# A graph attention layer on one core: register loads moved to other points of a macro's program, and the order of TensorE's and ScalarE's slots changed

## The chip, the cores and the metric

The kernel runs on one core of a Trainium2 chip. The metric is the device time of one execution in microseconds (us); smaller is better. Engines are named TensorE (PE, with PEld for its weight loads), VectorE (DVE), ScalarE (ACT), GpSimd (POOL) and SyncE (SP). Each engine has a sequencer that reads the engine's program in order, works on registers, waits for semaphores and hands the work on; in the rows its own instructions carry a q behind the engine's name.

## The reference

6250 nodes with 128 features, 100,000 edges sorted by destination, 8 heads of 16.

```
hf = x @ W_fc;  el, er = per-head dot products of hf with attn_l, attn_r
e  = leaky_relu(el[src] + er[dst], 0.2)
m  = segment_max(e, dst);  ex = exp(e - m[dst]);  denom = segment_sum(ex, dst)
gat  = segment_sum(ex / denom[dst] * hf[src], dst) + bias
esum = segment_sum(edge_attr @ W_e + b_e, dst)
out = layernorm(x + gat + hf / (indeg + 1) + esum / max(indeg, 1))
```

## The kernel before, in words

The edges lie in 782 tiles of 128, the nodes in 49 blocks of 128. A column is a pair of a tile and a block that it touches; there are 832 of them, taken as 52 macros of 16 columns. The maxima, exponents and sums of a macro are made one after the other by all the engines, and the macros follow each other with the largest score so far carried from one to the next.

The five engines have programs of their own, ordered by hand and tied by semaphores:

- GpSimd gathers, tile by tile, the 128 source rows of a tile into the ring `G` of 64 tiles (line 475). Every eight tiles it waits until the products have used the place. After every fourth tile it raises `quarters_landed` (line 468).
- SyncE loads the edge features into `rows`, two macros ahead at most.
- ScalarE, in its `slot(u)`: `nodes` for the macro (line 769), then it waits for VectorE's `fd` and makes `fac` (line 794), then `take_el(u + 1)`, which loads 16 places from `gtab`, waits for `quarters_landed`, copies `el_now` (line 775), waits for TensorE's transpose and writes `startS` (line 778). Then one half of `ST`, the exponents (lines 783 and 784), the other half of `ST`, and `S` widened to float32 (line 788).
- VectorE, in its `slot(u)`: node maxima from `absent` (line 1054) to the node parts (line 1082), `carry`, `fz`, `fl` and `fd` (1085 to 1092), the add of the sums of macro u - 1 into `acc` (line 1002), the scan of the runs of u + 1 (line 1019), `zz` to `zd` (1101 to 1117), the 16 products (line 1135), masks, the one-hot `Sb` of u + 2 (line 994) and `start_rep` (line 989).
- TensorE, in its `slot(u)`: the sums of macro u - 1 (`sums`, lines 596 and 601), the transposes of `start_rep` and `el_now` of u + 1 (lines 615 and 617), the edge values of u (`to_edges`, line 579, into `ps_t`), the transposes of the runs and of `Sb` of u + 1 (lines 621 and 629), and the maxima of u + 1 (`maxima_to_nodes`, line 579, into `ps_f`). In the last slot, where nothing begins, `to_edges` stands ahead of the sums of macro 50.

Which block, tile or place of `G` a column has is known only at run time. `columns` (line 345) loads 16 or 17 such numbers from a table in SBUF into registers of one engine with one instruction, `TENSOR_LOAD`: `ks` (from `ktab`) and `gs` (from `gtab`) on VectorE, `ks` and `gs` on ScalarE, `banks` (from `btab`, 17 words a macro) on TensorE. The load is done by the sequencer, which goes on when it is finished. Of the 52 slots, 48 stand in a hardware loop of two slots a turn (lines 668, 809 and 1166), which ends in a jump back.

In the program before, `banks` is loaded at the head of `sums`; VectorE's `ks` at the head of its slot; its `gs` between the wait for the exponents and the first product.

Of the kernel before, what the change touches and what calls it, by code (L numbers as in the profile page):

```python
# [22 lines left out]
ENG = mybir.EngineType  # L23
# [32 lines left out]
def gat_layer(nc, x, src, dst, ef, w_fc, attn_l, attn_r, bias, w_e, b_e, out):  # L56
    N, D = x.shape
    H, DH = attn_l.shape
# [4 lines left out]
    MC = 16  # L63
    COLS = ET + NT + (-(ET + NT)) % MC
    NM = COLS // MC
    NB = -(-COLS // P)
    CP = NB * P
    KD = NT
    RING = 2
# [22 lines left out]
    with ExitStack() as ctx:  # L92
# [18 lines left out]
        er_tab = er_parts[:, 0, :]  # L111
# [11 lines left out]
        ktab = sb("ktab", [1, CP], I32)  # L123
        ttab = sb("ttab", [1, CP], I32)

        btab = sb("btab", [1, CP // MC * (MC + 1)], I32)
# [216 lines left out]
        def columns(engine, table, m, n, most, pitch=MC):  # L343

            return nc.values_load_multi_w_load_instructions(  # L345
                table[0:1, bass.ds(m * pitch, n)], engines=(engine,), min_val=0, max_val=most,
                skip_runtime_bounds_check_because="the tables are counts that end at the shapes' numbers of tiles")[1]
# [161 lines left out]
        def _(pe):  # L509
# [69 lines left out]
                    last = nc.tensor.matmul(o, one_hot, part, start=s == 0, stop=s == 2)  # L579
                return last  # L580

            def sums(m, r, round_m):


                banks = columns(ENG.PE, btab, m, MC + 1, 1, MC + 1)
                pe.wait_ge(ef_loaded[r], round_m)
                pe.wait_ge(onehots_widened, m + 1)
                pe.wait_ge(weight_columns_ready, m + 1)
                pe.wait_ge(sums_added, m * MC + 1)
                with pe.If(banks[MC] < 1):  # L590
                    for c in range(MC):
                        if c % QC == 0:
                            pe.wait_ge(products_ready, m * MC + (c + QC))
                        if c == 0:

                            nc.tensor.matmul(ps_main[1][:, 0:ROW], zeros_b[:, 0:P], zeros_b[:, 0:ROW], start=True,  # L596
                                             stop=False, skip_group_check=True)
                            o = ps_main[0][:, 0:ROW]
                        else:
                            o = ps_pair[:, bass.ds(banks[c] * BANK, ROW)]  # L600
                        nc.tensor.matmul(o, S[:, r, c, :], rows[:, r, c, 0:ROW], start=c == 0, stop=True,  # L601
                                         skip_group_check=True).then_inc(columns_summed, 1)
                with pe.Else():
                    for c in range(MC):
                        if c % QC == 0:
                            pe.wait_ge(products_ready, m * MC + (c + QC))
                        if c > 0:
                            pe.wait_ge(sums_added, m * MC + (c + 1))
                        nc.tensor.matmul(ps_main[0][:, 0:ROW], S[:, r, c, :], rows[:, r, c, 0:ROW],
                                         start=True, stop=True, skip_group_check=True).then_inc(columns_summed, 1)  # L610

            def turn_el(m, r):

                pe.wait_ge(starts_laid, m + 1)
                nc.tensor.transpose(start_t, start_rep[:, :, :].rearrange("p c h -> p (c h)"), ident[:, :])
                pe.wait_ge(el_taken, m + 1)
                nc.tensor.transpose(el_t, el_now[:, r, :, :].rearrange("p c h -> p (c h)"), ident[:, :]).then_inc(el_turned, 1)  # L617
# [15 lines left out]
            def maxima_to_nodes(m, r):  # L633
                pe.wait_ge(run_parts_ready, m + 1)
                for c in range(MC):
                    last = exact(mu[:, c * (H + 1):(c + 1) * (H + 1)], Sb[:, r, c, :],
                                 [top(V[:, c, s, :]) for s in range(3)])
                last.then_inc(maxima_at_nodes, 1)

            def to_edges(m):  # L640

                pe.wait_ge(turned_onehots_placed, m * 2 + 4)
                pe.wait_ge(er_staged, m * MC + MC)
                pe.wait_ge(node_parts_ready, m + 1)
                for c in range(MC):
                    last = exact(edge_v[:, c, :], ST[:, c, :], [top(nodes3[:, s, :, :])[:, :, c] for s in range(3)])
                last.then_inc(node_values_at_edges, 1)

            def slot(u, rn, rm, round_m, begin):

                if not begin:
                    to_edges(u)
                if rm is not None:
                    sums(u - 1, rm, round_m)
                if begin:
                    turn_el(u + 1, rn)
                    to_edges(u)
                if begin:
                    turn_runs(u + 1)
                    turn_S(u + 1, rn)  # L660
                    maxima_to_nodes(u + 1, rn)

            turn_el(0, 0)
            turn_S(0, 0)
            turn_runs(0)
            maxima_to_nodes(0, 0)
            slot(0, 1, None, None, True)
            with pe.Fori(0, LOOPS) as i:
                for j in range(RING):
                    slot(i * RING + (1 + j), j, j, i * G16 + G16, True)  # L670
            for u in range(LOOPS * RING + 1, NM):
                slot(u, (u + 1) % RING, (u - 1) % RING, ((u - 1) // RING + 1) * G16, u + 1 < NM)
            sums(NM - 1, (NM - 1) % RING, ((NM - 1) // RING + 1) * G16)


            pe.wait_ge(biases_loaded, 48)
# [36 lines left out]
        def _(act):  # L713
# [44 lines left out]
            def place_ST(m, h):  # L758
                if h == 0:
                    act.wait_ge(node_values_at_edges, m + 1)  # L760
                act.wait_ge(onehots_turned, m * 2 + h + 1)
                nc.scalar.activation(ST[:, h * (MC // 2):(h + 1) * (MC // 2), :].rearrange("p c n -> p (c n)"),  # L762
                                     ps_st[h][:, :].bitcast(BF16), ACT.Copy).then_inc(turned_onehots_placed, 1)

            def stage_er(m):

                ks = columns(ENG.Activation, ktab, m, MC, KD)
                for c in range(MC):
                    nc.scalar.activation(nodes3[:, :, H:2 * H, c], er_parts[:, :, bass.ds(ks[c] * H, H)], ACT.Copy).then_inc(er_staged, 1)  # L769

            def take_el(m, r):
                gs = columns(ENG.Activation, gtab, m, MC, GMAX)
                act.wait_ge(quarters_landed, act.value_load(dtab[0:1, bass.ds(m, 1)], min_val=1, max_val=NQ))  # L773
                for c in range(MC):
                    last = nc.scalar.activation(el_now[:, r, c, :], G[:, bass.ds(gs[c] + D, H)], ACT.Copy)  # L775
                last.then_inc(el_taken, 1)
                act.wait_ge(el_turned, m + 1)
                nc.scalar.activation(startS[:, :], start_t, ACT.Copy).then_inc(starts_placed, 1)  # L778

# [10 lines left out]
            def slot(u, r, rn, begin):  # L790

                stage_er(u)
                act.wait_ge(fac_exponent_ready, u + 1)
                nc.scalar.activation(fac[:, :], fd[:, :], ACT.Exp).then_inc(fac_ready, 1)  # L794
                if begin:
                    take_el(u + 1, rn)
                    place_ST(u + 1, 0)
                weights(u, r)
                if begin:
                    place_ST(u + 1, 1)  # L800
                    widen(u + 1, rn)

            act.sem_inc(node_values_at_edges, 1)
            take_el(0, 0)
            place_ST(0, 0)
            place_ST(0, 1)
            widen(0, 0)
# [47 lines left out]
        def _(dve):  # L855
# [185 lines left out]
            def slot(u, r, main, begin, ahead):  # L1041


                if main:
                    ks = columns(ENG.DVE, ktab, u - 1, MC + 1, KD)
                else:
                    ks = columns(ENG.DVE, ktab, u, 1, KD)
                k0 = ks[-1]
                soft = Chain(dve, soft_steps, u * SOFT)

                er_k0 = er_tab[:, bass.ds(k0 * H, H)]
                mu_v = mu.rearrange("p (c w) -> p c w", w=H + 1)
                dve.wait_ge(maxima_at_nodes, u + 1)
                soft.done(nc.vector.tensor_scalar(absent[:, :], mu_v[:, :, H:H + 1].rearrange("p c o -> p (c o)"),
# [28 lines left out]
                                        ALU.subtract).then_inc(node_parts_ready, 1)  # L1083

                soft.done(nc.vector.tensor_copy(carry[:, :], MH[:, :, MC - 1]))
                soft.done(nc.vector.tensor_tensor(fz[:, 0, :], m_old[:, :], er_k0, ALU.add))
                soft.done(nc.vector.tensor_tensor(fz[:, 1, :], MH[:, :, 0], er_k0, ALU.add))
                soft.after()
# [1 line left out]
                                                         op0=ALU.mult, op1=ALU.max))  # L1090
                soft.after()
                nc.vector.tensor_tensor(fd[:, :], fl[:, 0, :], fl[:, 1, :], ALU.subtract).then_inc(fac_exponent_ready, 1)  # L1092
                if main and begin:
                    add_in(u - 1, ks)
                if begin:
# [34 lines left out]
                    rescale()  # L1130

                dve.wait_ge(edge_weights_ready, u + 1)
                gs = columns(ENG.DVE, gtab, u, MC, GMAX)
                for c in range(MC):
                    nc.vector.tensor_tensor(rows[:, r, c, HF:EX].rearrange("p (h d) -> p h d", d=DH),  # L1135
                                            G[:, bass.ds(gs[c], D)].rearrange("p (h d) -> p h d", d=DH),
# [144 lines left out]
```

## Time and profile before

| | |
|---|---|
| median of 3 runs | 1184.51 us (1183.19 to 1185.69) |
| the profiled execution | 1182.8 us, its span 1181.0 us |
| TensorE's mean granted clock in it | 0.784 |
| busy: PE, PEld | 804.2 us (68%), 677.3 us (57%) |
| busy: DVE, ACT, POOL | 745.4 (63%), 503.4 (43%), 792.4 (67%) |
| DMA | 108 GB/s over the span |

The span goes from the first instruction to the last. Busy time does not hold the sequencers' own instructions, so a register load shows as idle time of its engine. The first 66 us of the span build the tables, and from 1098 us on the nodes are finished; the macros lie between.

### The profile page before, as it was taken

What the parts mean: (1) busy time and instruction counts of PE and PEld (TensorE: products, weight loads), DVE (VectorE), ACT (ScalarE), POOL (GpSimd) and SP (SyncE); (2) the same over time, 40 slices, a digit from 0 to 9 for tenths busy, and PEclk for the clock granted to TensorE, in tenths of its full rate; (3) what the DMA queues carried; (4) which work ended last, traced back from release to release, by engine and by line L of the source; (5) the groups of instructions that cost most, each with busy time, mean ns of one, the idle gap of its engine ahead of it and who ended that gap; (6) DMA issues with size and microseconds to landing.
All of it is one profiled execution on the core that took longest, in us unless ns stands there. A gap on an engine that the chain in (4) does not pass through costs nothing.

```text
span 1181.0 us, 32765 instructions
## 1 busy us (share of the span) xinstructions
PE 804.2 (68%) x8240; PEld 677.3 (57%) x8241; DVE 745.4 (63%) x2673; ACT 503.4 (43%) x2248; POOL 792.4 (67%) x825
## 2 busy tenths in 40 slices
PE   6236777676767767776777676777676767775663
PEld 6225666565656655555566555656565656564663
DVE  5637565757575756575657565666665666664794
ACT  4244444444434343435343535353535353532276
POOL 3577777777777777777777777767777767700461
PEclk9657877786878877878788778787886777887897
DMA  7533434343434444444344444444443434422153
GB/s 211 142 76 94 128 100 120 95 125 95 124 96 124 115 105 102 120 102 118 98 122 111 109 102 118 105 109 108 110 121 99 107 103 105 111 64 74 32 144 89
DMA packets 179776, 127.91 MB, mean 108 GB/s; under 512 B 27702, under 2 KB 166998, under 8 KB 179622
## 3 DMA queue, kind: packets, MB, share of 16 engines
q1 hardware_dynamic: 151206, 70.01, 21.1%
q0 software_dynamic: 25248, 54.96, 20.2%
q10 hardware_dynamic: 3168, 1.57, 0.5%
q14 instruction: 141, 1.16, 0.3%
q8 instruction: 13, 0.21, 0.1%
HBM read 119.83 MB, written 6.60 MB: 107 GB/s over the span
## 4 chain that ended last, share of the span: by engine, by line
DVE 31%; PE 21%; issue 18%; DVEq 9%; ACT 8%; ACTq 5%; POOL 5%; DMA 2%; SPq 0%; POOLq 0%
PE ps_pair L601 9%; DVE rows L1135 8%; DVEq L345 7%; PE ps_t L579 6%; DVE Sb L994 5%; POOL G L475 5%; ACT el_now L775 3%; ACTq L345 3%; ACT ST L762 3%; ACTq L773 2%; PE ps_st L629 2%; DVEq L1135 1%; DVE upmax L1065 1%; DVE MH L1069 1%; DVE muH L1059 1%
## 5 line engine op out<-in xcount | busy, mean ns | idle before, releaser
L475 POOL DMA_INDIRECT G<-node_table,srcT x782 | 744.4, 952 | 263.2 <-issue 228.5
L601 PE MATMUL ps_pair<-rows,S 128*128 128x265 f32 x1664 | 481.2, 458 | 0.0
L601 PEld LDWEIGHTS ps_pair<-rows,S 128*128 128x128 f32 x1664 | 383.6, 234 | 85.2
L1135 DVE TENSOR_TENSOR rows<-G,ps_e 128x128 f32<-128x128 f32 x832 | 171.4, 280 | 85.5 <-issue 85.5
L794 ACT ACTIVATE fac<-fd 128x8 f32<-128x8 f32 x52 | 10.8, 209 | 361.7 <-DVE fd L1092 361.7
L762 ACT ACTIVATE ST<-ps_st 128x1024 bf16<-128x1024 bf16 x104 | 105.5, 1016 | 100.7 <-PE ps_st L629 97.0
L596 PE MATMUL ps_pair<-zeros_b 128*128 128x265 bf16 x52 | 19.6, 378 | 187.6 <-DVE rows L1135 166.4
L775 ACT ACTIVATE el_now<-G 128x8 f32 x832 | 95.8, 201 | 116.3 <-issue 63.8
L1002 DVE TENSOR_TENSOR acc<-acc,ps_pair 128x265 f32 x104 | 44.9, 431 | 150.2 <-PE ps_pair L601 140.5
L994 DVE TENSOR_TENSOR Sb<-ps_e,dlocT 128x2048 bf16<-128x2048 f32 x52 | 118.5, 2280 | 0.0
L596 PEld LDWEIGHTS ps_pair<-zeros_b 128*128 128x128 bf16 x52 | 5.3, 103 | 192.5 <-DVE rows L1135 190.7
L769 ACT ACTIVATE nodes<-er_parts 128x24 f32 x832 | 99.4, 231 | 0.0
L788 ACT ACTIVATE S<-Sb 128x2048 f32<-128x2048 bf16 x52 | 98.9, 1902 | 0.0
L617 PE MATMUL ps_x<-ident,el_now 128*128 128x128 f32 x52 | 17.7, 341 | 108.3 <-ACT el_now L775 108.2
L579 PE MATMUL ps_t<-nodes,ST 128*128 128x16 bf16 x2496 | 81.1, 191 | 7.5 <-DVE nodes L1082 7.5
L579 PE MATMUL ps_f<-V,Sb 128*128 128x9 bf16 x2496 | 73.2, 169 | 18.9 <-DVE V L1038 18.9
L579 PEld LDWEIGHTS ps_f<-V,Sb 128*128 128x128 bf16 x2496 | 69.7, 99 | 26.1 <-DVE V L1038 26.0
L579 PEld LDWEIGHTS ps_t<-nodes,ST 128*128 128x128 bf16 x2496 | 76.3, 100 | 13.5 <-issue 7.7
L617 PEld LDWEIGHTS ps_x<-ident,el_now 128*128 128x128 f32 x52 | 7.5, 144 | 124.5 <-ACT el_now L775 124.0
L1019 DVE TENSOR_TENSOR_SCAN runmax<-startS,ps_x 128x128 f32<-128x128 f32 x52 | 21.8, 419 | 77.8 <-ACT startS L778 74.3
L629 PE MATMUL ps_st<-ident_b,Sb 128*128 128x128 bf16 x832 | 68.4, 247 | 0.0
L629 PEld LDWEIGHTS ps_st<-ident_b,Sb 128*128 128x128 bf16 x832 | 64.6, 115 | 1.2
(201 smaller groups left out, 853.4 us busy)
## 6 DMA issues: line engine op xcount, KB each, us to landing
rows<-edge_attr SPq DMA_DIRECT2D x832, 64.0 KB
G<-node_table,srcT POOLq DMA_INDIRECT x782
node_table<-acc SPq DMA_DIRECT2D x12, 272.0 KB
G<-x SPq DMA_DIRECT2D x6, 448.0 KB, 4.6
G<-node_table SPq DMA_DIRECT2D x6, 448.0 KB, 5.5
out<-S SPq DMA_DIRECT2D x6, 448.0 KB, 3.3
acc<-x ACTq DMA_DIRECT2D x6, 256.0 KB, 7.2
acc<-x SPq DMA_DIRECT2D x6, 256.0 KB, 6.7
```

The source lines that it names most:

```text
L345: return nc.values_load_multi_w_load_instructions(table[0:1, bass.ds(m * pitch, n)], engines=(engine,), min_val=0, max_val=most, skip_runt ...
L475: nc.gpsimd.indirect_dma_start(out=G[:, t % GR * TW:(t % GR + 1) * TW], out_offset=None, in_=node_table[:, :], in_offset=bass.IndirectOffs ...
L579: last = nc.tensor.matmul(o, one_hot, part, start=s == 0, stop=s == 2)
L601: nc.tensor.matmul(o, S[:, r, c, :], rows[:, r, c, 0:ROW], start=c == 0, stop=True, skip_group_check=True).then_inc(columns_summed, 1)
L629: last = nc.tensor.transpose(ps_st[h][:, :].bitcast(BF16)[:, a * P:(a + 1) * P], Sb[:, r, h * (MC // 2) + a, :], ident_b[:, :])
L762: nc.scalar.activation(ST[:, h * (MC // 2):(h + 1) * (MC // 2), :].rearrange("p c n -> p (c n)"), ps_st[h][:, :].bitcast(BF16), ACT.Copy). ...
L769: nc.scalar.activation(nodes3[:, :, H:2 * H, c], er_parts[:, :, bass.ds(ks[c] * H, H)], ACT.Copy).then_inc(er_staged, 1)
L775: last = nc.scalar.activation(el_now[:, r, c, :], G[:, bass.ds(gs[c] + D, H)], ACT.Copy)
L788: nc.scalar.activation(S[:, r, :, :], Sb[:, r, :, :], ACT.Copy).then_inc(onehots_widened, 1)
L994: nc.vector.tensor_tensor(Sb[:, r, :, :], iota_p.unsqueeze(1).to_broadcast([P, MC, P]), dlocT[:, bass.ds(m * MC, MC)].unsqueeze(2).to_broa ...
L1002: return nc.vector.tensor_tensor(a, a, ps_main[bank_][:, 0:ROW], ALU.add)
L1135: nc.vector.tensor_tensor(rows[:, r, c, HF:EX].rearrange("p (h d) -> p h d", d=DH), G[:, bass.ds(gs[c], D)].rearrange("p (h d) -> p h d", ...
```

## The change

`banks` is loaded by a function of its own, `bank_values`, at the head of TensorE's slot. The slot itself is cut at another point: it begins with `banks` and `to_edges(u)` and goes over the runs, `Sb` and maxima of u + 1 to the sums of u and the transposes of u + 2. In the loop the order of the matmuls stays as it was; only the load and the jump's place in it differ. At the end the sums of macro 50 now stand ahead of `to_edges(51)`. On ScalarE `take_el(u + 1)` stands ahead of the wait for `fd`, and its last part, `startS`, is a function of its own behind `fac`. On VectorE `ks` is loaded between `carry` and `fz`, and `gs` behind `fd`, ahead of the add.

```diff
-            def sums(m, r, round_m):
-                banks = columns(ENG.PE, btab, m, MC + 1, 1, MC + 1)
+            def bank_values(m):
+                return columns(ENG.PE, btab, m, MC + 1, 1, MC + 1)
+            def sums(m, r, round_m, banks):
                 pe.wait_ge(ef_loaded[r], round_m)
...
-            def slot(u, rn, rm, round_m, begin):
-                if not begin:
-                    to_edges(u)
-                if rm is not None:
-                    sums(u - 1, rm, round_m)
-                if begin:
-                    turn_el(u + 1, rn)
-                    to_edges(u)
+            def slot(u, r, rn, round_u, begin, ahead):
+                banks = bank_values(u)
+                to_edges(u)
                 if begin:
                     turn_runs(u + 1)
                     turn_S(u + 1, rn)
                     maxima_to_nodes(u + 1, rn)
+                sums(u, r, round_u, banks)
+                if ahead:
+                    turn_el(u + 2, r)
...
                 last.then_inc(el_taken, 1)
+            def place_starts(m):
                 act.wait_ge(el_turned, m + 1)
                 nc.scalar.activation(startS[:, :], start_t, ACT.Copy).then_inc(starts_placed, 1)
...
                 stage_er(u)
+                if begin:
+                    take_el(u + 1, rn)
                 act.wait_ge(fac_exponent_ready, u + 1)
                 nc.scalar.activation(fac[:, :], fd[:, :], ACT.Exp).then_inc(fac_ready, 1)
                 if begin:
-                    take_el(u + 1, rn)
+                    place_starts(u + 1)
                     place_ST(u + 1, 0)
...
-                if main:
-                    ks = columns(ENG.DVE, ktab, u - 1, MC + 1, KD)
-                else:
-                    ks = columns(ENG.DVE, ktab, u, 1, KD)
-                k0 = ks[-1]
...
                 soft.done(nc.vector.tensor_copy(carry[:, :], MH[:, :, MC - 1]))
+                if main:
+                    ks = columns(ENG.DVE, ktab, u - 1, MC + 1, KD)
+                else:
+                    ks = columns(ENG.DVE, ktab, u, 1, KD)
+                k0 = ks[-1]
...
                 nc.vector.tensor_tensor(fd[:, :], fl[:, 0, :], fl[:, 1, :], ALU.subtract).then_inc(fac_exponent_ready, 1)
+                gs = columns(ENG.DVE, gtab, u, MC, GMAX)
                 if main and begin:
                     add_in(u - 1, ks)
...
                 dve.wait_ge(edge_weights_ready, u + 1)
-                gs = columns(ENG.DVE, gtab, u, MC, GMAX)
                 for c in range(MC):
```

## Rows read from the trace of the kernel before

**Rows 1.** The page, the chain that ended last: shares of the span by engine.
```profile
DVE 31%; PE 21%; issue 18%; DVEq 9%; ACT 8%; ACTq 5%; POOL 5%; DMA 2%; SPq 0%; POOLq 0%
```
**Rows 2.** Instructions on `absent`: ns min/median/max, first and last start in us.
```profile
L1054 DVE TENSOR_SCALAR absent<-ps_f x52: 160/174/192, 69.5 to 1070.0; 128x16 f32<-128x16 f32 x52
```
**Rows 3.** GpSimd's on `G`, the same columns; then idle until: us, times.
```profile
L475 POOL DMA_INDIRECT G<-node_table,srcT x782: 942/947/1307, 39.5 to 1031.6; - x196
...
  issue: 228.5, 742
  DVE rows L1135: 15.6, 24
```
**Rows 4.** Timeline, VectorE, 604 to 645: start, us, instruction, [idle before <-releaser].
```profile
606.19 0.17 DVE L1054 TENSOR_SCALAR absent<-ps_f 128x16 f32<-128x16 f32 x1 [1.05 <-issue]
...
609.90 0.17 DVE L1092 TENSOR_TENSOR fd<-fl 128x8 f32<-128x8 f32 x1
613.66 1.01 DVE L1002 TENSOR_TENSOR acc<-acc,ps_pair 128x265 f32 x2 [3.60 <-PE ps_pair L601]
...
619.05 3.25 DVE L1135 TENSOR_TENSOR rows<-G,ps_e 128x128 f32<-128x128 f32 x16 [1.47 <-issue]
...
624.93 0.19 DVE L1054 TENSOR_SCALAR absent<-ps_f 128x16 f32<-128x16 f32 x1
```
**Rows 5.** Timeline, ScalarE, 604 to 626.
```profile
610.10 0.21 ACT L794 ACTIVATE fac<-fd 128x8 f32<-128x8 f32 x1 [7.79 <-DVE fd L1092]
611.96 1.81 ACT L775 ACTIVATE el_now<-G 128x8 f32 x16 [1.65 <-issue]
...
620.45 1.91 ACT L769 ACTIVATE nodes<-er_parts 128x24 f32 x16
```
**Rows 6.** Timeline, TensorE's matmuls, 604 to 626.
```profile
603.42 10.10 PE L601 MATMUL ps_pair<-rows,S 128*128 128x265 f32 x32
...
614.11 1.56 PE L579 MATMUL ps_t<-nodes,ST 128*128 128x16 bf16 x48
...
617.22 1.38 PE L579 MATMUL ps_f<-V,Sb 128*128 128x9 bf16 x48 [0.51 <-DVE V L1038]
622.66 0.40 PE L596 MATMUL ps_pair<-zeros_b 128*128 128x265 bf16 x1 [4.07 <-DVE rows L1135]
```
**Rows 7.** Instructions of line 345, the register loads, whole span.
```profile
L345 DVEq TENSOR_LOAD <-ktab x53: 561/1357/1371, 66.9 to 1090.3; - x53
...
L345 DVEq TENSOR_LOAD <-gtab x52: 1108/1120/1136, 87.7 to 1076.4; - x52
L345 PEldq TENSOR_LOAD <-btab x52: 1361/4036/4060, 88.0 to 1084.5; - x52
```
**Rows 8.** Line 345 on TensorE, 555 to 717.
```profile
L345 PEldq TENSOR_LOAD <-btab x9: 1361/4036/4045, 558.9 to 715.2; - x9
```
**Rows 9.** Line 345, 617 to 640.
```profile
L345 PEldq TENSOR_LOAD <-btab x2: 1364/2704/4045, 618.1 to 637.3; - x2
```
**Rows 10.** Line 614, head of `turn_el` on TensorE's sequencer, 604 to 614.
```profile
L614 PEldq ALU_OP  x1: 32/32/32, 609.6 to 609.6; - x1
```
**Rows 11.** Line 668, the jump of TensorE's loop, 595 to 600.
```profile
L668 PEldq COMPARE_BRANCH  x1: 221/221/221, 598.1 to 598.1; - x1
L668 PEldq FUSED_REGOPS  x1: 68/68/68, 598.3 to 598.3; - x1
```
**Rows 12.** Line 1166, the jump of VectorE's loop, 600 to 606.
```profile
L1166 DVEq COMPARE_BRANCH  x1: 63/63/63, 601.8 to 601.8; - x1
L1166 DVEq FUSED_REGOPS  x1: 85/85/85, 604.6 to 604.6; - x1
```
**Rows 13.** Windows: length, busy us (xcount) by engine, PEclk, DMA share, GB/s.
```profile
603.22:609.10 5.88, 5.88 (x15) 4.57 (x16) 4.50 (x11) 0.00 (x0) 4.36 (x6) 0.51 0.31 75
```
**Rows 14.** Timeline, TensorE's matmuls, 1058 to 1100.
```profile
1061.32 1.56 PE L579 MATMUL ps_t<-nodes,ST 128*128 128x16 bf16 x48
...
1073.24 1.54 PE L579 MATMUL ps_t<-nodes,ST 128*128 128x16 bf16 x48 [7.49 <-DVE nodes L1082]
...
1089.96 7.32 PE L601 MATMUL ps_pair<-rows,S 128*128 128x265 f32 x32
```
**Rows 15.** Line 468, GpSimd's counter of quarters landed, 1015 to 1040.
```profile
L468 POOLq EVENT_SEMAPHORE  x5: 17/17/17, 1016.4 to 1034.8; - x5
```

More of the change, by code:

```diff
@@ L666, in _ @@
             maxima_to_nodes(0, 0)
-            slot(0, 1, None, None, True)
+            turn_el(1, 1)
+            slot(0, 0, 1, G16, True, True)
             with pe.Fori(0, LOOPS) as i:
                 for j in range(RING):
-                    slot(i * RING + (1 + j), j, j, i * G16 + G16, True)
+                    slot(i * RING + (1 + j), (1 + j) % RING, j, i * G16 + (1 + (1 + j) // RING) * G16, True, True)
             for u in range(LOOPS * RING + 1, NM):
-                slot(u, (u + 1) % RING, (u - 1) % RING, ((u - 1) // RING + 1) * G16, u + 1 < NM)
-            sums(NM - 1, (NM - 1) % RING, ((NM - 1) // RING + 1) * G16)
+                slot(u, u % RING, (u + 1) % RING, (u // RING + 1) * G16, u + 1 < NM, u + 2 < NM)
             pe.wait_ge(biases_loaded, 48)
@@ L804, in _ @@
             take_el(0, 0)
+            place_starts(0)
             place_ST(0, 0)
@@ L1041, in slot @@
             def slot(u, r, main, begin, ahead):
-                if main:
-                    ks = columns(ENG.DVE, ktab, u - 1, MC + 1, KD)
-                else:
-                    ks = columns(ENG.DVE, ktab, u, 1, KD)
-                k0 = ks[-1]
                 soft = Chain(dve, soft_steps, u * SOFT)
-                er_k0 = er_tab[:, bass.ds(k0 * H, H)]
                 mu_v = mu.rearrange("p (c w) -> p c w", w=H + 1)
@@ L1085, in slot @@
                 soft.done(nc.vector.tensor_copy(carry[:, :], MH[:, :, MC - 1]))
+                if main:
[3 more added lines that the diff above has]
+                k0 = ks[-1]
+                er_k0 = er_tab[:, bass.ds(k0 * H, H)]
                 soft.done(nc.vector.tensor_tensor(fz[:, 0, :], m_old[:, :], er_k0, ALU.add))
```

## The prediction

> **What bounds the kernel now.** I read the page first. GpSimd is busy 792 us of 1181, TensorE 804, VectorE 745; no engine is full, and the chain that ended last is a mixture with 18% of "issue" and 14% in the register code of VectorE and ScalarE [rows 1]. So the question is the lap of one macro, not a busy share. VectorE's `absent` runs once per macro, 52 times from 69.5 to 1070.0 us: 1000.5 / 51 = 19.62 us a lap [rows 2].
>
> Second, GpSimd's gathers. Each takes 0.947 us and the next starts 228.5 / 742 = 0.31 later, 1.255 us apart [rows 3]; 782 gathers over 52 macros are 15.04 a macro, **18.87 us a lap**. They start at 39.5 and the last at 1031.6, and only 24 of their gaps are ended by VectorE's products (the ring of 64 tiles is full): 15.6 us, less the ordinary 24 x 0.31, is 8.2 us of real waiting [rows 3]. So GpSimd is already within 0.8 us a lap of being the bound. It is the floor under any gain in the macros.
>
> Third, what holds the lap at 19.62. Take the macro whose edge matmuls start at 614.11. VectorE: `absent` 606.19, `fd` ends 610.06, then 3.60 idle until the sums end and the add at 613.66, products 619.05 to 622.30, `Sb`, next `absent` 624.93 [rows 4]. ScalarE waits 7.79 us for `fd`, then 1.65 in its register loads, and takes `el_now` 611.96 to 613.77 [rows 5]. TensorE: sums 603.42 to 613.5, transposes, edges at 614.11, maxima done at 618.60, then 4.07 idle, sums at 622.66 [rows 6]. Two rings close almost together: `fd` -> `el_now` -> transpose -> edges -> exponent -> products -> `absent` -> `fd`, and TensorE's own.
>
> Fourth, the loads (L345). One `TENSOR_LOAD` of 16 or 17 words takes 1.12 and 1.36 us on VectorE, and on TensorE a median of 4.04, 1.36 at least [rows 7]. Of nine consecutive ones, from 558.9 to 715.2, the median is 4.04 and the shortest 1.361 [rows 8]: the first, the fifth and the ninth are the short ones. In 617 to 640 the two are 4.045, at 618.1, and 1.364, at 637.3 [rows 9]. One in four is short: the table steps by 17 words a macro, and every fourth macro begins where ScalarE's and VectorE's 16-word steps always begin. The change moves the load, not its address, so the price stays 0.75 x 4.04 + 0.25 x 1.36 = 3.37 us a macro. TensorE's idle 4.07 is put down to VectorE's products, but four products, 0.2 apart, are done at 619.9; the load from 618.1 lasts to 622.2, and the sums start 0.5 later. The load is the true releaser.
>
> **The change part by part.**
>
> *TensorE's load leaves the gap before the sums.* Sums can start when the maxima are issued (618.6) and the fourth product is done. Products start 1.12 earlier (below), so the fourth ends near 618.7 and the sums start near 619.1: 3.6 us earlier after the edges in a macro with a long load, about 1.5 in one with a short load. Edges to sums falls from 8.55 to 5.0.
>
> *It goes between the transposes and the edges.* What hides it is that TensorE's sequencer is ahead of its array: at 609.6 it was already at line 614, behind the sums [rows 10], which end at 613.5 and whose last pass starts some 0.4 before [rows 6]: 3.5 us ahead. If `el_now` is there, the load starts about 0.7 after that and ends 4.04 later, near 614.3, 0.5 to 0.9 after the transposes. If `el_now` is late, the sequencer stands at the transpose and the whole 4.04 lies before the edges. Bounds per macro: 0 and 4.04 + 0.55. I take the first where TensorE is the late one and the second where the gathers are, since the gathers then have room to lose.
>
> *The loop's jump on TensorE* moves with it: from the jump at 598.1 to the next instruction at 598.3 is 0.28 us [rows 11], every second macro, hidden as the load is; it costs 0.28 at most at the new place. On VectorE the same jump takes from 601.8 to 604.6, 2.8 us [rows 12]. If TensorE's were that dear at its new place, 2.5 more would fall on every second macro. The Trainium skill (Runtime: NRT & Kernel Launch, Instruction fetch mechanics) says a taken branch whose target is outside the two pages held must fetch them, and gives TensorE the larger instruction memory; by that rule TensorE's 0.28 stays 0.28 wherever the jump stands. The traces' two prices agree with it.
>
> *VectorE's `ks` load* leaves the slot's start, where after the jump it lay between `start_rep` and `absent`: 1.05 idle [rows 4], about every second macro, 0.5 us a macro gone; elsewhere `Sb` covered it. It now stands between `carry` and `fz`: `fd` comes 1.36 later. *The `gs` load* (1.12) leaves the path exponent -> products, and stands after `fd`, in the 3.60 idle. Both fit there only while that idle lasts. VectorE's own lap with no waiting for sums: 18.74 (606.19 to 624.93) - 3.60 - 1.12 + 1.36 + 1.12 = **16.5 us**.
>
> *ScalarE* takes `el_now` before waiting for `fd`. After its `nodes` (620.45 to 622.36 [rows 5]) and 1.65 of loads it could start near 624 instead of 630.7: nothing waits for `fd` there any more. `startS` stands behind `fac` now, so the scan waits for `fd` + 0.5; that is inside VectorE's 16.5, which has two loads after `fd`.
>
> *TensorE's lap*: edges to sums 5.0, sums 9.1 to 10.1, 0.75 for transposes, 0.6 of load left over: 15.5 to 16.5. With nothing hidden 5.0 + 9.6 + 0.4 + 3.4 + 0.7 = 19.1. The sums are slow at first: in 603.22 to 609.10 the granted clock is 0.51 (near the 1.2 GHz level) and 15 passes fit [rows 13], 0.4 us each; the 32 of the last sums, after little idle, take 7.32 [rows 14], 0.23 each, near the 2.4 GHz level. The idle ahead of the sums goes, and I expect the slow stretch to fall on the edges' small matmuls in part. I count no gain for it, only in the low end.
>
> So VectorE 16.5, TensorE about 16.5 (19.1 at worst), GpSimd 18.87: **the gathers become the bound** and the gain in the macros is what GpSimd waited, plus the lag built up behind it.
>
> *The sum.* GpSimd's last gather ends 8.2 earlier than 1031.6 + 0.95 = 1032.55, at 1024.3. The last step of its quarter counter is at 1034.8 before [rows 15], hence 1026.6 after. Macro 50 needs the step three before (steps are four gathers, 5.0 us, apart, the last one nearer), about 1013.6. Then 0.1 + 1.8 for `el_now`, 0.1, a load of 4.04 and 0.6: edges of macro 49 at 1020.2. Those of macro 50 follow a VectorE lap of 16.5 later: 1036.7, where they were at 1061.32 [rows 14]: **-24.6**.
>
> *The end.* Before, the last slot ran its edges (1073.24) before the sums of macro 50, so those and the last sums end at 1097.28, 36.0 after 1061.32 [rows 14]. After, sums 50 stand ahead of them: start +5.0, end +14.1, edges 51 at +15.4, exponent +18.2, products +18.7 to +21.9, two adds to +23.1, last sums +23.4 to +30.8: **-5.2**.
>
> Sum: -29.8 on the profiled execution's 1182.8 (span 1181.0): 1153.0. The median of the runs shown, 1184.5, lies 1.7 above it: 1154.7, and I say **1155**.
>
> **The rivals.**
>
> A. *The load is not hidden and TensorE holds the lap at 19.1 or more* (long wait at `el_now`, or a dearer jump, 2.5 / 2 = 1.2 more). For it: the sequencer stands at each late `el_now`. Against: then `el_now` stops being late and the sequencer gets ahead again. At 19.1, 0.5 x 48 = 24 of lag remains to be had at most, at 19.6 none; with the end's 5: 1165 to 1180. I put it at 1172.
>
> B. *Slower*: TensorE's clock. The idle moves in front of edges, small matmuls which may not raise it, and the sums then run at the lower level longer. A pass costs 5.88 / 15 = 0.39 or a little more instead of 0.23. From sums of 10.4 on, with the load unhidden, the lap passes 19.62; eight passes more at the low level (sums of 11.2 us) give 20.7, + 1.1 x 48 - 5 = +48: 1232. For it: right after the idle before the sums the clock is 0.51 [rows 13]. The Trainium skill (TensorE: Matmul & The Clock Gate) warns of gaps between bursts in the same sense; the rows agree that the clock falls in a gap. Against: the gap isn't longer than now.
>
> C. *Nothing moves*: a `columns` load doesn't leave its place or VectorE's 33 numbers at once must be copied, and what is won before the sums is lost before the edges: 1184. The rows show no such copying now.
>
> D. *GpSimd is no floor*, the gathers' 0.30 gap shrinks: nothing in rows 3 says so; the time would go by laps of 16.5, but no gather ends before 1024, so it is 1147 at the least.
>
> **How the numbers follow.** Forecast 0.74 (own range 1148 to 1164), A 0.15, B 0.04, C 0.05, D 0.02. The range 1147 to 1173 takes in D and half of A. About 0.2% (2.4 us) is what can be told from no change: faster 0.90, same 0.05 (C and A's end), slower 0.05.
>
> **What would show it.** `absent` 18.9 us apart on average, gathers with hardly a gap ended by VectorE's products and the last one ending near 1024; `fac` no longer waiting 361.7 us for `fd`, `el_now` waiting for GpSimd's count instead; TensorE's idle before L596 down from 4 to under 1 us, and idle before the edges instead; products right behind the exponent, 0.5 after it; the last slot's sums 50 before edges 51. Wrong would be: a lap of 19.6 with TensorE's load between `el_now` and the edges on the chain each time (A), or sums over 10.4 us (B).

## The result, and the profile after

| | before | after |
|---|---|---|
| median of 4 runs | 1183.93 us (1183.19 to 1185.69) | **1146.34 us** (1145.34 to 1147.07) |
| ratio | | **0.968**, 95% interval 0.9663 to 0.9697 |
| profiled execution, its span | 1182.8, 1181.0 us | 1146.6, 1144.8 us |
| mean granted TensorE clock | 0.784 | 0.771 |

The kernel is 3.2% faster, 37.6 us at the medians and 36.2 between the profiled executions. The forecast was 1155 with a range of 1147 to 1173: the right side and the right mechanism, but 0.7 us below the range. Busy times changed little (VectorE 745.4 to 748.4, GpSimd 792.4 to 790.9, TensorE 804.2 to 820.2). What changed is the chain that ended last: before it was a mixture without GpSimd's gathers in front [rows 1], now they carry it. The page of the changed kernel, the chain by engine:

```profile
POOL 41%; issue 30%; DVE 10%; PE 9%; DMA 3%; POOLq 3%; ACT 3%; DVEq 2%; SPq 0%; ACTq 0%
```

Most of the 30% of "issue" belongs to GpSimd as well. The instructions on `G` and on `absent` (ns min/median/max, first and last start; then what ended the idle time, us and times), against [rows 2, 3]:

```profile
L475 POOL DMA_INDIRECT G<-node_table,srcT x782: 940/944/1085, 38.4 to 1017.4; - x196
...
  issue: 233.5, 766
  DMA node_table<-acc: 12.5, 1
  DMA G<-node_table,srcT: 2.4, 8
  DVE rows L1139: 2.1, 7
...
L1052 DVE TENSOR_SCALAR absent<-ps_f x52: 160/176/189, 68.2 to 1037.8; 128x16 f32<-128x16 f32 x52
```

The gathers run from 38.4 to 1017.4 with seven gaps ended by the products instead of 24, and those of ordinary length. 979.0 / 781 = 1.2535 us apart, x 15.04 = 18.85 us a macro. `absent` is now 969.6 / 51 = 19.01 us apart. The waits of the changed kernel: engine, line, what it waited for; us in total, times, longest:

```profile
POOL G L475 <- issue: 233.5, 766, 0.3
ACT el_now L774 <- POOLq L468: 222.7, 43, 23.9
...
PE ps_t L579 <- issue: 155.6, 48, 4.6
...
ACT fac L797 <- DVE fd L1096: 60.2, 27, 4.4
```

ScalarE's `el_now` waits for GpSimd's count of landed quarters, 43 times of 52, and `fac` waits 60.2 us for `fd` instead of 361.7. TensorE's edges wait 155.6 us for "issue": that is its register load, now in front of them. One macro and the start of the next, the timeline of TensorE's matmuls, 595 to 615, against [rows 6], and the load of the next macro:

```profile
598.55 1.54 PE L579 MATMUL ps_t<-nodes,ST 128*128 128x16 bf16 x48 [4.55 <-issue]
599.93 0.46 PE L622 MATMUL ps_f<-ident,runmax 128*128 128x128 f32 x1
600.17 1.91 PE L630 MATMUL ps_st<-ident_b,Sb 128*128 128x128 bf16 x16
601.88 1.47 PE L579 MATMUL ps_f<-V,Sb 128*128 128x9 bf16 x48
603.61 0.40 PE L597 MATMUL ps_pair<-zeros_b 128*128 128x265 bf16 x1 [0.26 <-DVE rows L1139]
603.81 8.84 PE L602 MATMUL ps_pair<-rows,S 128*128 128x265 f32 x32
612.49 0.27 PE L616 MATMUL ps_x<-ident,start_rep 128*128 128x128 f32 x1
612.60 0.27 PE L618 MATMUL ps_x<-ident,el_now 128*128 128x128 f32 x1
612.71 1.55 PE L579 MATMUL ps_t<-nodes,ST 128*128 128x16 bf16 x48
```

```profile
L345 PEldq TENSOR_LOAD <-btab x1: 1366/1366/1366, 609.8 to 609.8; - x1
```

Edges to sums is 5.06 us where it was 8.55; the wait of 4.07 before the sums is 0.26, and a wait of 4.55 stands before the edges. In the next macro the edges follow the transposes with no gap, but its load is one of the short ones: 1.37 us from 609.8, over before the sums end at 612.65. Only short loads leave no gap at all in this trace; what is left of a long one when the sequencer is ahead shows further down.

### The profile page after: what moved, and what is told of

Its sections match the earlier page's. It is cut to its first block, busy times and chain, and to the rows that moved or that the text cites. A ratio compares the mean times of both kernels' runs of the same rounds, so it can differ in the third digit from the quotient of the medians.

```text
span 1144.8 us, 32741 instructions
## 1 busy us (share of the span) xinstructions
PE 820.2 (72%) x8240; PEld 696.9 (61%) x8241; DVE 748.4 (65%) x2673; ACT 496.6 (43%) x2248; POOL 790.9 (69%) x825
## 4 chain that ended last, share of the span: by engine, by line
POOL 41%; issue 30%; DVE 10%; PE 9%; DMA 3%; POOLq 3%; ACT 3%; DVEq 2%; SPq 0%; ACTq 0%
POOL G L475 41%; PE ps_pair L602 3%; POOLq L473 3%; DVE rows L1139 2%; PE ps_t L579 1%; DMA G<-node_table,srcT 1%; DVE Sb L998 1%; DVE rows L1214 1%; ACT ST L761 1%; PE ps_st L630 1%; DVEq L345 1%; DMA attn_b<-attn_r 1%; ACT el_now L774 1%; PE ps_pair L527 1%; DMA G<-node_table 1%
## 5 line engine op out<-in xcount | busy, mean ns | idle before, releaser
L475 POOL DMA_INDIRECT G<-node_table,srcT x782 | 741.9, 949 | 250.6 <-issue 233.5
L602 PE MATMUL ps_pair<-rows,S 128*128 128x265 f32 x1664 | 475.9, 454 | 0.0
L579 PE MATMUL ps_t<-nodes,ST 128*128 128x16 bf16 x2496 | 80.6, 190 | 155.6 <-issue 155.6
L1106 DVE TENSOR_TENSOR zz<-el_now,ps_t 128x128 f32<-128x128 f32 x52 | 14.7, 282 | 123.2 <-PE ps_t L579 103.0
L630 PE MATMUL ps_st<-ident_b,Sb 128*128 128x128 bf16 x832 | 91.0, 296 | 0.0
L630 PEld LDWEIGHTS ps_st<-ident_b,Sb 128*128 128x128 bf16 x832 | 85.8, 142 | 2.4
L579 PEld LDWEIGHTS ps_f<-V,Sb 128*128 128x128 bf16 x2496 | 74.4, 105 | 9.0 <-DVE V L1042 7.7
L579 PE MATMUL ps_f<-V,Sb 128*128 128x9 bf16 x2496 | 76.0, 170 | 5.1 <-DVE V L1042 4.6
L1090 DVE TENSOR_TENSOR fz<-m_old,er_parts 128x8 f32<-128x8 f32 x52 | 8.7, 167 | 62.0 <-issue 62.0
L493 POOL TENSOR_TENSOR rows<-be_b,S 128x896 f32<-128x896 f32 x7 | 12.7, 1808 | 47.3 <-DVE S L1192 47.3
```

Source lines behind the costliest of these rows:

```text
L475: nc.gpsimd.indirect_dma_start(out=G[:, t % GR * TW:(t % GR + 1) * TW], out_offset=None, in_=node_table[:, :], in_offset=bass.IndirectOffs ...
L630: last = nc.tensor.transpose(ps_st[h][:, :].bitcast(BF16)[:, a * P:(a + 1) * P], Sb[:, r, h * (MC // 2) + a, :], ident_b[:, :])
```

## The experiments

Twelve kernels were run in three sets of four, each set on one chip with the kernel before beside it: first single parts of the change and a table laid out anew, then the change without each part, then gathers left out and the last slot. The kernel before had medians of 1181.55, 1186.77 and 1184.73 us in the three sets, 0.4% apart, so each ratio is to its own set's kernel, and kernels of different sets can't be told apart more finely than that. The kernels with one gather in four left out compute from stale rows.

**ScalarE's part alone** (`take_el` ahead of the wait for `fd`, `startS` behind `fac`).

```diff
                 stage_er(u)
+                if begin:
+                    take_el(u + 1, rn)
                 act.wait_ge(fac_exponent_ready, u + 1)
                 nc.scalar.activation(fac[:, :], fd[:, :], ACT.Exp).then_inc(fac_ready, 1)
                 if begin:
-                    take_el(u + 1, rn)
+                    place_starts(u + 1)
```

> ScalarE's part alone on the kernel before. Theory (one ring through fd -> el_now is cut, the other through the load ahead of the sums stays, and GpSimd's gathers are the floor at 18.85 us a lap): TensorE's ring is 8.55 + 9.6 + 0.6 = 18.8 us with a long load and 16.7 with a short one, so the lap falls close to GpSimd's; without the last slot's new order: 1152 to 1162 us. Rival (TensorE's load is what counts, el_now isn't): 1178 to 1186.

1150.41 us, ratio 0.9739 (0.9723 to 0.9755): a little below the range. This part alone takes off 31.1 us, where the whole change took 37.6. Its waits:

```profile
ACT el_now L775 <- POOLq L468: 402.5, 50, 24.0
POOL G L475 <- issue: 233.1, 764, 0.5
PEld ps_pair L596 <- DVE rows L1140: 190.6, 51, 4.8
```

`el_now` waits for GpSimd 50 times; TensorE's wait before the sums (its load) is as long as before, 190.6 us for 190.7, and costs next to nothing: the gathers are the later ones.

**TensorE's part alone** (`banks` ahead of the edges, the slot cut anew).

```diff
             def slot(u, r, rn, round_u, begin, ahead):
+                banks = bank_values(u)
+                to_edges(u)
...
+                sums(u, r, round_u, banks)
```

> TensorE's part alone. Theory: el_now still comes after fd, so the sequencer stands at the transpose and the load's 3.4 us (mean) lie whole between el_now and the edges, in a ring of 19.3 us: lap 22.5, + 3.2 x 48 = some +150, less 5 at the end: 1310 to 1345 us. Rival (the sequencer's lead hides the load whatever else happens): 1165 to 1185.

1379.71 us, ratio 1.168 (1.166 to 1.1699): **198 us slower**, on the theory's side and 35 us beyond its range. Its `absent` and its waits:

```profile
L1053 DVE TENSOR_SCALAR absent<-ps_f x52: 160/174/193, 67.6 to 1269.4; 128x16 f32<-128x16 f32 x52
```

```profile
PE ps_x L618 <- ACT el_now L774: 202.4, 52, 19.3
...
PE ps_t L579 <- issue: 185.2, 52, 4.6
```

1201.8 / 51 = 23.6 us a lap. TensorE's sequencer waits for `el_now` 52 times of 52, so it is never ahead, and the load follows each time. Why the lap is 23.6 and not the 22.5 of the theory was not taken apart. The lead that rows 10 showed exists only if nothing in front of the load waits.

**VectorE's part alone** (`ks` behind `carry`, `gs` behind `fd`).

```diff
                 soft.done(nc.vector.tensor_copy(carry[:, :], MH[:, :, MC - 1]))
+                    ks = columns(ENG.DVE, ktab, u - 1, MC + 1, KD)
...
+                gs = columns(ENG.DVE, gtab, u, MC, GMAX)
...
                 dve.wait_ge(edge_weights_ready, u + 1)
-                gs = columns(ENG.DVE, gtab, u, MC, GMAX)
```

> VectorE's part alone. Theory: the ring through fd gets 1.36 longer (ks ahead of fd) and 1.12 + 0.5 shorter (gs out of the way of the products, ks no longer behind the jump): 0.26 a lap less, 12 us: 1168 to 1178 us. Rival (the gs load leaves the path and ks is hidden, as the edit looks): 1.6 a lap less, down to GpSimd's floor: 1150 to 1160.

1159.18 us, ratio 0.9815 (0.9799 to 0.9831): below the theory's range and inside the rival's. `absent`, and the wait for the `ks` load at its new place:

```profile
L1048 DVE TENSOR_SCALAR absent<-ps_f x52: 155/164/189, 68.1 to 1045.8; 128x16 f32<-128x16 f32 x52
```

```profile
DVE fz L1086 <- issue: 61.3, 52, 1.3
```

977.7 / 51 = 19.17 us a lap, 0.45 less than 19.62, where the theory had 0.26 and the rival 1.6. The theory's mechanism is the nearer one, and the waits show which of its terms were off: `ks` costs 61.3 / 52 = 1.18 us before `fz` and not 1.36; the products' wait for "issue" fell from 85.5 us to 6.5, with 12.3 us of waiting for the exponents in its place, so `gs` out of the way is worth some 66.7 / 52 = 1.28 and not 1.12; the third, the jump's 26.9 us of "issue" before `absent`, is gone as put (0.5 a macro). GpSimd's gathers run from 38.4 to 1018.5 us here: hardly later than with the whole change, so this part alone nearly ends GpSimd's waiting too.

**The kernel before, `btab` at 20 words a macro.**

```diff
+    BP = 20
-        btab = sb("btab", [1, CP // MC * (MC + 1)], I32)
+        btab = sb("btab", [1, CP // MC * BP], I32)
-                banks = columns(ENG.PE, btab, m, MC + 1, 1, MC + 1)
+                banks = columns(ENG.PE, btab, m, MC + 1, 1, BP)
```

> The kernel before with btab at 20 words a macro instead of 17, so that every macro's first word lies at a multiple of 16 bytes; nothing else. Theory (the 4.04 us of three loads in four come from where the table's row starts): all 52 loads take 1.36, the sums start at the products, the ring through fd stays: 1165 to 1176 us. Rival (TensorE's loads are slow for another reason, such as matmuls in flight): 39 loads stay at 4.04 and the time at 1184.

1191.34 us, ratio 1.0078 (1.0059 to 1.0098): the loads did what the theory said, the time the opposite, by 0.8%. The load, and one macro of TensorE's timeline:

```profile
L346 PEldq TENSOR_LOAD <-btab x52: 1356/1364/1551, 89.0 to 1096.8; - x52
```

```profile
641.11 1.57 PE L580 MATMUL ps_t<-nodes,ST 128*128 128x16 bf16 x48
642.51 0.45 PE L622 MATMUL ps_f<-ident,runmax 128*128 128x128 f32 x1
642.76 1.91 PE L630 MATMUL ps_st<-ident_b,Sb 128*128 128x128 bf16 x16
...
657.39 0.27 PE L616 MATMUL ps_x<-ident,start_rep 128*128 128x128 f32 x1
661.79 0.33 PE L618 MATMUL ps_x<-ident,el_now 128*128 128x128 f32 x1 [4.13 <-ACT el_now L776]
```

All 52 loads are near 1.36. The sums end earlier, but `el_now` still comes with `fd`, so TensorE's idle moves from before the sums to before the edges, 4.13 us here. The 16 transposes of `Sb` that follow take 1.91 us, where the kernel before took 1.06 at 615.65. `ST` waits for them, and the exponents stand behind its first half on ScalarE. The lap is 19.9 us (`absent` 70.6 to 1084.7) for 19.6. That the slow transposes are the whole of it was not tried apart.

**The change without one part each.**

> The change without ScalarE's part. Theory: the ring fd -> el_now -> load -> edges measured 23.6 us a lap with TensorE's part alone; VectorE's part took 0.5 off the lap when alone: 23.1 a lap, 1345 to 1365 us. Rival (VectorE's freed load repays what TensorE's costs): under 1250.

Without ScalarE's part 1353.75 us, ratio 1.1409 (1.1371 to 1.1447).

> The change without VectorE's part. Theory: GpSimd's gathers set the lap (18.84) whether or not VectorE's loads lie in the path: 1146 to 1151 us. Rival (all three parts are needed): over 1160.

Without VectorE's 1147.87 us, 0.9688 (0.9657 to 0.9718), not to be told from the change's 0.968.

> The change without TensorE's part (load at the head of the sums, old order of the last slot). Theory: GpSimd's lap again, and the end without its new order, as with ScalarE's part alone, less 1 us for the gs load: 1148 to 1152 us. Rival (TensorE's part is worth its own share of the macros): over 1160.

Without TensorE's 1150.51 us, 0.9693 (0.9672 to 0.9715). All three as the theory had it. ScalarE's part is needed, and it alone makes TensorE's harmless. VectorE's, which was worth 22.4 us alone, adds nothing that these runs can tell once the gathers set the lap; TensorE's adds 1.5 us by the ratios and 4.2 by the medians, too little to be sized across sets.

**The change with `btab` at 20 words** (the edit above on the changed kernel).

> The change with btab at 20 words a macro, so that all of TensorE's loads take 1.36. Theory (GpSimd's pace in the macros; the load counts only once, in the edges that follow the last el_now): 0 to 3 us less than the change, 1143 to 1146. Rival (the load between el_now and the edges is on the path of each macro): 39 x 2.7 = 100 less.

1144.92 us, 0.9647 (0.9626 to 0.9669), in the theory's range; the interval overlaps the change's. 39 loads of 4.04 turned into 1.36 are worth no 100 us, so the load is not on the path of each macro.

**One gather in four left out, from tile 64 on.**

```diff
+            def gathered(t):
+                return t < GR or t % GQ != 2
...
-                nc.gpsimd.indirect_dma_start(
+                if gathered(t):
+                    nc.gpsimd.indirect_dma_start(
```

> The kernel before with one gather in four left out from tile 64 on (the places keep what they held, so the output isn't the reference's). Theory (the ring through fd sets its lap, not GpSimd): 1176 to 1184 us. Rival (GpSimd already sets the lap of the kernel before): 1020 to 1100.

> The change with the same gathers left out. Theory (GpSimd's pace is the only thing that holds the changed kernel's macros; their own lap is 15.5 to 16.5): from about macro 4 on 2.4 to 3.3 us a lap less: 1000 to 1040 us. Rival (TensorE's load between el_now and the edges holds the lap at 18.8 to 19.1): 1135 to 1147.

On the kernel before 1181.79 us, 0.9974 (0.9959 to 0.9989): a quarter less of GpSimd's work, and of the gathers' DMA traffic with it, buys 0.3%. On the changed kernel **1035.98 us**, 0.874 (0.8723 to 0.8758). Both lie in the theory's ranges. The second one's `absent`, how its gathers' gaps ended, and TensorE's wait before the edges:

```profile
L1057 DVE TENSOR_SCALAR absent<-ps_f x52: 159/178/189, 68.9 to 928.9; 128x16 f32<-128x16 f32 x52
```

```profile
  issue: 170.2, 552
  DVE rows L1144: 108.1, 43
```

```profile
PE ps_t L584 <- issue: 51.5, 40, 4.3
```

860.0 / 51 = 16.9 us a lap with the slow first macros in it; two `absent` in mid-run, 601.80 and 618.35, are 16.55 apart. GpSimd now waits 108.1 us for products. This settles it: before, GpSimd had time to spare; after, it is the bound, and the engines' own lap is about the 16.5 that the prediction worked out. With `el_now` in time in nearly every macro, TensorE's edges wait 51.5 / 40 = 1.3 us for what is left of the load, where the change has 155.6 / 48 = 3.2.

**The last slot's order alone**, on the kernel before.

```diff
-                if not begin:
-                    to_edges(u)
                 if rm is not None:
                     sums(u - 1, rm, round_m)
                 if begin:
                     turn_el(u + 1, rn)
-                    to_edges(u)
+                to_edges(u)
```

> The kernel before with the last slot's order alone changed: sums of macro 50 ahead of to_edges(51). Theory: sums 50 start about 6 us sooner, with their load, and the edges 51 some 6 later; in all 3 to 6 less: 1176 to 1181 us. Rival (the order at the end is worth nothing, the edges' delay eats it): 1182 to 1185.

1184.58 us, 0.9997 (0.9987 to 1.0007): the rival, nothing. The end of TensorE's timeline, for [rows 14]:

```profile
1064.84 1.56 PE L579 MATMUL ps_t<-nodes,ST 128*128 128x16 bf16 x48
...
1073.28 0.39 PE L596 MATMUL ps_pair<-zeros_b 128*128 128x265 bf16 x1 [3.95 <-DVE rows L1133]
1073.46 9.06 PE L601 MATMUL ps_pair<-rows,S 128*128 128x265 f32 x32
1082.36 1.56 PE L579 MATMUL ps_t<-nodes,ST 128*128 128x16 bf16 x48
1091.20 0.39 PE L596 MATMUL ps_pair<-zeros_b 128*128 128x265 bf16 x1 [7.28 <-DVE acc L1000]
1091.38 8.64 PE L601 MATMUL ps_pair<-rows,S 128*128 128x265 f32 x32
```

The sums of 50 do come first, but the edges of 51 move from 11.9 to 17.5 us after the edges of 50. The last sums wait 7.28 us, for an add that VectorE makes only behind the products of 51, and then take 8.64 instead of 7.32. Edges 50 to the end of the sums is 35.2 us for 36.0.

**A version on top.** The change, with `btab` at 20 words and the add and the rescaling of the last slot ahead of its products, as everywhere else.

```diff
-                if main and begin:
+                if main:
                     add_in(u - 1, ks)
...
-                if begin:
-                    rescale()
+                rescale()
...
-                if not begin:
-
-                    add_in(u - 1, ks)
-                    rescale()
```

> The change, with btab at 20 words a macro and, in the last slot, the add of the sums of 50 and the rescaling ahead of the products of 51, as in every other slot. Theory (the last sums wait 6 us for an add that stands behind 3.3 us of products): 2 to 4 less than after_p20: 1141 to 1144 us. Rival (the last sums wait for something else): 1144 to 1147.

**1140.74 us**, ratio 0.9625 (0.9606 to 0.9644), below the change's interval: it is faster than both kernels, than the change by about 0.5%. It lies just under the theory's range; against the change with 20 words alone the intervals overlap, so what the last slot's part gives is seen in the trace and not in the time. The edges of 51 and the last sums:

```profile
1043.48 1.56 PE L580 MATMUL ps_t<-nodes,ST 128*128 128x16 bf16 x48
1047.74 0.29 PE L598 MATMUL ps_pair<-zeros_b 128*128 128x265 bf16 x1 [2.69 <-DVE rows L1139]
1047.86 9.01 PE L603 MATMUL ps_pair<-rows,S 128*128 128x265 f32 x32
```

The last sums start 4.3 us after the edges of 51, where the change has 7.7.

## Why the prediction was right or wrong

**The mechanism: right, and shown.** The ring through `fd` and `el_now` is cut, the gathers become the bound (the pair with gathers left out), and the engines' lap of 16.5 was measured at 16.55. The lead of TensorE's sequencer hides most of the load when `el_now` is there and nothing of it when it isn't; 155.6 us of it stand open before the edges, but beside GpSimd's pace. The lap of 19.1 of rival A did not come: with gathers missing the same kernel runs 16.55. Nor did its dearer jump: at its new place each of TensorE's 23 jumps takes 0.27 or 0.28 us to the next instruction. Rival B did not come either; the sums of the macro shown take 8.84 against 9.1 to 10.1, and none takes 10.4. (Two of B's numbers were slips: 19.62 less 5.0, 0.4, 3.4 and 0.7 leaves 10.1 for the sums and not 10.4, and eight passes at 0.39 for 0.23 are 1.3 us and not 1.6.) C's copying did not show: VectorE's loads still come 53 and 52 times, at 1.37 and 1.11 us for 1.36 and 1.12. D's gap did not shrink, 233.5 / 766 = 0.305 for 0.308; its bound, that no gather ends before 1024, is the one that failed.

**The step that failed: the end of the last gather,** put at 1024.3 and measured at 1018.3. The sum took 8.2 us of waiting off it, and the range's low end had the same 1024 in it. First to last start was 992.1 us before and is 979.0 now: 13.1 us less, not 8.2. The waits for "issue" of the kernel before, and the gathers of the kernel whose last slot alone was changed:

```profile
POOL G L475 <- issue: 228.5, 742, 2.1
```

```profile
L475 POOL DMA_INDIRECT G<-node_table,srcT x782: 940/944/1172, 40.0 to 1033.9; - x196
```

- The 8.2 us at gaps ended by the products were right (8.3 over the ordinary, in three of the 24); those gaps are of ordinary length now.
- 2.2 us were overlooked. Of the 742 gaps put down to "issue" two are longer than the ordinary 0.305, by 0.4 and 1.8 us; the mean of 0.308 took them for ordinary. The longest is 0.3 now. What ended those two the profile doesn't say.
- 2.5 us are the gathers themselves: 952 ns in the mean before, 949 now (medians 947 and 944). The kernel with the last slot's order alone changed has 944 as well, with macros as before, so this is a difference between executions and not the change's. So is the start, 1.1 us earlier at 38.4: the profiles here scatter between 37.6 and 40.8 in that.

So of the 6.0 us some 2.2 could be read from the trace before, and 3.6 could not: they are chance.

**Step by step from there** (forecast, measured, in us of the span): edges of macro 49 at 1020.2, 1014.1, so -6.1; from them to the edges of 50 16.5, 15.4, so -1.1; edges 50 to the end of the last sums 30.8, 33.2, so +2.4; the nodes' part behind it unchanged in the forecast, 83.7 to 82.0 in fact, so -1.7. -6.4 in all: 29.8 forecast, 36.2 between the profiled executions. The way from the counter of macro 50 to the edges was right, 6.6 us forecast and 6.4 measured from its step at 1007.7. The end in the trace, against [rows 14]:

```profile
1014.11 1.52 PE L579 MATMUL ps_t<-nodes,ST 128*128 128x16 bf16 x48 [3.95 <-issue]
...
1029.54 1.56 PE L579 MATMUL ps_t<-nodes,ST 128*128 128x16 bf16 x48 [0.66 <-issue]
...
1045.64 1.56 PE L579 MATMUL ps_t<-nodes,ST 128*128 128x16 bf16 x48 [0.40 <-issue]
1053.33 0.39 PE L597 MATMUL ps_pair<-zeros_b 128*128 128x265 bf16 x1 [6.12 <-DVE acc L1006]
1053.51 9.27 PE L602 MATMUL ps_pair<-rows,S 128*128 128x265 f32 x32
```

The start of the last sums was right (+23.4 forecast, +23.8 here). That they take 7.4 us was wrong: after 6.12 us idle they take 9.27, a thing that the rows for a start after idle (10.1) had shown. The 1.7 of the nodes' part is unexplained; it is 80.4 to 83.7 in the profiles of all kernels here, with no order that I see.

**The range.** Its low end rested on D's 1024, a floor from the trace before. Without all five long gaps the gathers of that trace need 981.7 us from first to last start, which puts the last start at 1021.1 instead of 1023.4; 2.3 us lower, the range would have held the result. Beyond that a bound that rests on a floor needs room for the floor's own scatter between executions, 3.6 us here. What the 8 us between 1147 and 1155 were, with the gathers ending at 1024 in both, the prediction doesn't say.

**The parts.** "0.5 to 0.9" for the load left over holds for some macros where the sequencer was ahead (0.66 and 0.40 in the rows above), but with the gathers out of the way the mean is 1.3. The end's 5.2 was 2.7, and its order alone was worth nothing.

## What to carry to other kernels

Before adding up the savings of an edit, work out every engine's undisturbed lap from its first and last instruction and the pace between waits: the second slowest engine caps the gain and names the next bound. And take that pace from gaps looked at one by one, not from a mean that can hold a few long waits. A register load was serial work of the sequencer here: of 4.04 us some 1.3 were left where the sequencer had run ahead, and all of it behind a wait, so cut the wait first; the load's move alone cost 198 us and the wait's move alone gave 31.

## What the runs showed of the hardware that I had not expected

- TensorE's `TENSOR_LOAD` of 17 words takes 4.04 us from a row that starts off a multiple of 16 bytes, counted from the table's start, and 1.36 us from one that starts on it: 39 of 52 long at 17 words (68 bytes) a macro, none at 20 (80 bytes). Only TensorE had rows off such a multiple, so it isn't known whether other engines' loads pay as well. The Trainium skill (Runtime: NRT & Kernel Launch, Instruction fetch mechanics) gives about 200 ns a register for such loads from HBM; from SBUF these runs show 1.36 / 17 = 0.08 us and 4.04 / 17 = 0.24 us.
- Where TensorE idles matters as well as how long. The windows of the changed kernel (length, busy us and count by engine, PEclk, DMA share, GB/s) over the wait, edges to maxima, and the sums:

```profile
592.49:598.55 6.06, 0.44 (x3) 0.14 (x2) 1.87 (x7) 1.61 (x13) 4.58 (x5) 0.84 0.60 155
598.55:603.55 5.00, 4.80 (x113) 4.65 (x113) 2.78 (x15) 2.28 (x5) 3.78 (x5) 0.50 0.24 56
603.61:612.65 9.04, 9.04 (x35) 7.40 (x36) 7.82 (x27) 5.48 (x33) 6.79 (x8) 0.82 0.45 111
```

  And of the kernel before over the edges and over the transposes of `Sb`:

```profile
614.11:615.51 1.40, 1.40 (x50) 1.40 (x50) 0.85 (x2) 0.28 (x1) 1.09 (x2) 1.00 0.64 171
615.65:616.71 1.06, 1.06 (x18) 0.88 (x15) 1.00 (x6) 0.41 (x1) 0.76 (x2) 1.00 0.64 172
```

  The lower level (1.2 GHz) now covers the edges and transposes behind the idle. The 48 small matmuls take 1.54 us at 0.50 and 1.56 at 1.00, the 16 transposes 1.91 and 1.06. Over the whole run the sums are busy 475.9 us for 481.2 and the transposes of `Sb` 91.0 for 68.4: moving the idle off the sums gave 5.3 us of them and cost 22.6 elsewhere, beside GpSimd's pace.
